# Attention scores of both heads from 64-row parts, a new order of a tile's steps, and the MoE down product by token

**Profiler page.** The page is one execution under the profiler, slowest core; times in us unless marked ns, Lnnn a source line. Parts: engine busy times, 40 slices in busy tenths (PEclk is TensorE's granted clock), DMA queues, the critical chain, the costliest instruction groups (busy, mean ns, idle before and its releaser), DMA issues.

```text
span 772.2 us, 15054 instructions
## 1 busy us (share of the span) xinstructions
PE 740.7 (96%) x5636; PEld 585.7 (76%) x5636; DVE 524.8 (68%) x1296; ACT 503.2 (65%) x966; POOL 72.0 (9%) x134
## 2 busy tenths in 40 slices
PE   7899999999999999999999999989999999999995
PEld 4677778877887887788788778868776776666663
DVE  5557666486666657666766765676559868877764
ACT  2576697678758777976877697669825554444432
POOL 1001000000100010001101000011001111010001
PEclk9999999999999999999999999999999999999998
DMA  5906004202500330150024006200053254444550
GB/s 152 261 22 145 1 2 115 50 2 49 130 2 2 81 85 5 30 137 28 3 55 110 2 12 141 96 15 14 1 111 76 51 139 97 98 102 106 124 126 27
DMA packets 29352, 54.09 MB, mean 70 GB/s; under 512 B 4192, under 2 KB 4832, under 8 KB 29280
## 3 DMA queue, kind: packets, MB, share of 16 engines
q1 hardware_dynamic: 29280, 53.13, 28.3%
HBM read 25.59 MB, written 2.36 MB: 36 GB/s over the span
## 4 chain that ended last, share of the span: by engine, by line
PE 84%; ACT 6%; DVE 4%; issue 3%; DMA 1%; POOL 1%; SPq 0%; DVEq 0%; POOLq 0%; ACTq 0%
PE sc L375 13%; PE sc L534 12%; PE ob L558 8%; PE mcb L458 8%; PE ob L387 7%; PE tb L398 7%; PE tb L387 7%; PE ob L398 6%; PE mcb L452 6%; PE mab L419 3%; ACT prob L616 3%; PE mcb L440 2%; PE mab L423 1%; ACT pt L608 1%; PE mcb L445 1%
## 5 line engine op out<-in xcount | busy, mean ns | idle before, releaser
L784 DVE TENSOR_REDUCE nmax<-sc 128x1 f32<-128x1024 f32 x128 | 155.7, 1218 | 124.9 <-PE sc L375 119.1
L616 ACT ACTIVATE prob<-sc,nmax 128x1024 f32<-128x1024 f32 x128 | 144.6, 1129 | 15.9 <-DVE nmax L784 15.9
L375 PE MATMUL sc<-kst,qst 128*128 128x512 f32 x496 | 146.3, 417 | 0.0
L608 ACT COPY pt<-ob 128x512 f32<-128x512 f32 x128 | 76.1, 594 | 63.3 <-PE ob L387 62.7
L534 PE MATMUL sc<-kst,qst 128*128 128x512 f32 x256 | 104.6, 490 | 0.0
L375 PEld LDWEIGHTS sc<-kst,qst 128*128 128x128 f32 x496 | 84.6, 191 | 11.0
L387 PE MATMUL ob<-ident,prob 128*128 128x128 f32 x512 | 79.8, 279 | 8.4 <-ACT att L622 4.6
L387 PE MATMUL tb<-ident,prob 128*128 128x128 f32 x512 | 80.0, 279 | 6.0 <-ACT prob L616 3.0
L608 ACT COPY pt<-tb 128x512 f32<-128x512 f32 x128 | 75.9, 593 | 14.7 <-PE tb L387 14.7
L534 PEld LDWEIGHTS sc<-kst,qst 128*128 128x128 f32 x256 | 48.0, 188 | 35.2 <-issue 29.5
L387 PEld LDWEIGHTS ob<-ident,prob 128*128 128x128 f32 x512 | 57.0, 141 | 21.6 <-ACT prob L616 8.0
(11 more groups left out here) (130 smaller groups left out, 1086.5 us busy)
## 6 DMA issues: line engine op xcount, KB each, us to landing
qst<-parts SPq DMA_DIRECT2D x56, 256.0 KB, 4.7
kst<-parts SPq DMA_DIRECT2D x64, 128.0 KB, 2.3
wb<-wrow SPq DMA_DIRECT2D x32, 256.0 KB, 4.8
prob<-wrow SPq DMA_DIRECT2D x32, 256.0 KB, 6.7
xn<-x_in SPq DMA_DIRECT2D x8, 256.0 KB, 6.6
out<-pt SPq DMA_DIRECT2D x8, 256.0 KB, 6.8
x<-x_in SPq DMA_DIRECT2D x3, 512.0 KB, 6.7
cw<-c_w SPq DMA_DIRECT2D x2, 515.0 KB, 5.0
```

Source lines behind the costliest of these rows:

```text
L375: last = nc.tensor.matmul(sc[h][:, kh * HALF:(kh + 1) * HALF], qst[par][h][:, low, qt * P:(qt + 1) * P], kst[par][h][:, kh * HALF:(kh + 1) ...
L608: nc.scalar.copy(ptile(n, u // HEADS)[:, h, 4 * fill:4 * fill + 4, :], pvbank(k)[:].rearrange("p (k c) -> p k c", c=P)).then_inc(pv_draine ...
L616: nc.scalar.activation(prob[h][:], sc[h][:], ACT.Exp, bias=nmax[:, u % 4:u % 4 + 1], accum_out=rowsum[:, par, u:u + 1]).then_inc(exp_done, 1)
L784: nc.vector.tensor_reduce(nmax[:, u % 4:u % 4 + 1], sc[h][:], AX.X, ALU.max, negate=True).then_inc(max_done, 1)
```

**Timings so far.**

| what | value |
|---|---|
| median of three runs | 773.59 us |
| the profiled execution: its own time | 774.02 us |
| the profiled execution: its span | 772.2 us, mean granted clock 0.993 |
| PE busy | 740.7 us (96%) |
| PEld (weight load) busy | 585.7 us (76%) |
| DVE busy | 524.8 us (68%) |
| ACT busy | 503.2 us (65%) |
| chain that ended last | PE 84%, ACT 6%, DVE 4%, issue 3% |
| one row maximum of the scores on DVE (L784), 128 of them | 1218 ns |
| one exponential on ACT (L616), 128 of them | 1129 ns |
| copy of the down sum after the last MoE tile on ACT (L757), from the chain | 0.59 us |
| all time that PE waited for another engine's row, summed over the list of waits | 19.6 us |

**Reference program.**

```python
q = (xl @ wq + bq).reshape(b_, s_, NH, DPH)      # NH = 2, DPH = 64; k and v likewise, then rotary on q and k
probs = jax.nn.softmax(jnp.einsum('bqhd,bkhd->bhqk', q, k), axis=-1)
att = jnp.einsum('bhqk,bkhd->bqhd', probs, v).reshape(b_, s_, h_)
x = x + att @ wo                                 # then the MLP
...
h = _silu_and_mul(xt @ w13_e.T)                  # for each of 16 experts
y = y + c_e[:, None] * (h @ w2_e.T)
...
y = y + _silu_and_mul(xt @ w13_s.T) @ w2_s.T
```

**Modification.** The stacked tensors and the DMAs that fill them go away. ScalarE and VectorE write the parts of q and k straight into `qk`, in which both heads lie in their own 64 rows, and the scores of a tile are 12 matmuls of 64 rows, the two heads in turn, for both heads at once, where they were 8 matmuls of 128 rows in two groups. Block 0 had this form already for its first two tiles (`direct_scores`). The scores of the next tile now come ahead of the transposes of the second unit of a tile, the product with v comes at odd units, and ScalarE and VectorE take both exponentials and both maxima of the next tile in the odd unit. In the MoE each down product is 4 matmuls with 128 tokens as the weights, which put tokens in rows, so that copy, transposes and one bank change fall away; `ybank` is `tb` and `ob` in turn. The last MoE tile is finished and stored in two halves. Some warm-up matmuls at the start are placed and counted differently.

```diff
-    return BLOCK_FILLS * n + 2 * u + half + (u + 1) // 2 - (1 if (n, u) > (0, 0) else 0)
+    return BLOCK_FILLS * n + 5 * (u // 2) + 2 * (u % 2) + half - (1 if (n, u // 2) > (0, 0) else 0)
 
 
 def o_fill(n, t):
 
-    return BLOCK_FILLS * BLOCKS - 1 if n * TILES + t == PV_TILES - 1 else BLOCK_FILLS * n + 5 * (t + 1) + 1
+    return BLOCK_FILLS * BLOCKS - 1 if n * TILES + t == PV_TILES - 1 else BLOCK_FILLS * n + 5 * (t + 1) + 3
...
-        parts = [sb(f"parts{i}", [P, 2, HALF], F32R) for i in range(2)]
-
-        qst = [[sb(f"qst{p}{h}", [P, 2, SEQ], F32R) for h in range(HEADS)] for p in range(2)]
-        kst = [[sb(f"kst{p}{h}", [P, SEQ], F32R) for h in range(HEADS)] for p in range(2)]
+        xlow = [sb(f"xlow{i}", [P, HALF], F32R) for i in range(2)]
+
+        qk = [[sb(f"qk{p}{i}", [P, 2, SEQ], F32R) for i in range(2)] for p in range(2)]
...
-        ybank, mbank = ob, mab
+        ybank, mbank = (tb, ob), mab
...
-            def stack(n, par, i):
-
-                cols = slice(i % 2 * HALF, (i % 2 + 1) * HALF)
-                sp.wait_ge(lo_done, QK * n + i + 1)
-                after(sp, scores_ready, UNITS * (n - 1))
-                for h in range(HEADS):
-                    for low in range(2):
-                        src, to = parts_of(n, i)[h * DH:(h + 1) * DH], slice(low * DH, (low + 1) * DH)
-                        if i < 2:
-                            src, dst = src[:, low, :], kst[par][h][to, cols]
-                        else:
-                            dst = qst[par][h][to, :, cols]
-                        sp.dma_start(dst.bitcast(F32), src.bitcast(F32)).then_inc(stacked[i], 16)
...
-            def direct_scores(t):
+                    nc.tensor.matmul(bank, zeros[:, 0:P], zeros[:], start=True, stop=True)
+
+            def scores(n, par, t):
 
                 if t == 0:
-                    pe.wait_ge(lo_done, 3)
-                else:
-                    pe.wait_ge(exp_done, 2 * t)
+                    pe.wait_ge(lo_done, QK * n + 3)
+                if t == TILES // 2:
+                    pe.wait_ge(lo_done, QK * (n + 1))
+                after(pe, exp_done, UNITS * n + HEADS * t)
                 for kh in range(2):
                     for ql, kl in ((0, 0), (1, 0), (0, 1)):
                         for h in range(HEADS):
                             rows = slice(h * DH, (h + 1) * DH)
-                            last = nc.tensor.matmul(sc[h][:, kh * HALF:(kh + 1) * HALF], xl2r[rows, ql, t * P:(t + 1) * P],
-                                                    parts[kh][rows, kl, :], start=(ql, kl) == (0, 0), stop=kl == 1)
+                            last = nc.tensor.matmul(sc[h][:, kh * HALF:(kh + 1) * HALF], qk[par][0][rows, ql, t * P:(t + 1) * P],
+                                                    qk[par][1][rows, kl, kh * HALF:(kh + 1) * HALF], start=(ql, kl) == (0, 0), stop=kl == 1)
                             if kh == 1 and kl == 1:
                                 last.then_inc(scores_ready, 1)
-
-            def scores(n, par, u):
-
-                h, qt, unit = u % HEADS, u // HEADS, UNITS * n + u
-                if u == (DIRECT if n == 0 else 0):
-                    for i in range(3):
-                        pe.wait_ge(stacked[i], stacked_by(n + 1))
-                if u == UNITS // 2:
-                    pe.wait_ge(stacked[3], stacked_by(n + 1))
-
-                for low in range(2):
-                    for kh in range(2):
-                        last = nc.tensor.matmul(sc[h][:, kh * HALF:(kh + 1) * HALF], qst[par][h][:, low, qt * P:(qt + 1) * P],
-                                                kst[par][h][:, kh * HALF:(kh + 1) * HALF], start=low == 0, stop=low == 1)
-                last.then_inc(scores_ready, 1)
...
+                    if u % 2 == 1 and u + 1 < UNITS:
+                        scores(n, par, u // 2 + 1)
+                    elif u % 2 == 1 and has_a:
+                        scores(n + 1, 1 - par, 0)
                     transpose_probs(n, u, 0)
                     transpose_probs(n, u, 1)
-                    if n == 0 and u + 2 < DIRECT:
-                        if u % 2 == 1:
-                            direct_scores(u // 2 + 1)
-                            warm_up(8)
-                    elif u + 2 < UNITS:
-                        scores(n, par, u + 2)
-                    elif has_a:
-                        scores(n + 1, 1 - par, u + 2 - UNITS)
+                    if n == 0 and u == 1:
+                        pe.wait_ge(proj_drained, A_FILLS)
+                        warm_up(6, mcb[:])
...
-                    if u >= 2 and u % 2 == 0:
+                    if u >= 3 and u % 2 == 1:
                         attend(n, par, u // 2 - 1)
-                    elif u == 0 and has_c:
+                    elif u == 1 and has_c:
                         attend(n - 1, 1 - par, TILES - 1)
...
-                nc.tensor.matmul(ybank[:], w2e[:, p, :] if p < PAIRS else w2s[:], hx[s], start=p == 0,
-                                 stop=p == PAIRS).then_inc(down_done, 1)
-
-            def finish(g):
-
-                pe.wait_ge(yt_done, g + 1)
-                if g + 2 < MTILES:
-                    pe.wait_ge(m_read, 3 * (g + 2) + 2)
-                else:
-                    pe.wait_ge(m_read, 3 * MTILES)
                 for t in range(HT):
-                    last = nc.tensor.transpose(mbank[:, t * P:(t + 1) * P], yt[:, t * P:(t + 1) * P], ident[:])
-                last.then_inc(f_filled, 1)
+                    last = nc.tensor.matmul(ybank[g % 2][:, t * P:(t + 1) * P], hx[s][:, t * P:(t + 1) * P],
+                                            w2e[:, p, :] if p < PAIRS else w2s[:], start=(p, t) == (0, 0), stop=(p, t) == (PAIRS, HT - 1),
+                                            skip_group_check=True)
+                last.then_inc(down_done, 1)
...
+            def exps_ahead(n, par, u, has_a):
+                if u < UNITS:
+                    exps(n, par, u)
+                elif has_a:
+                    exps(n + 1, 1 - par, u - UNITS)
+
             def iteration(n, par, has_a, has_c):
                 for u in range(UNITS):
+                    copy_probs(n, u, 0)
+                    if u == N2 and has_c:
+                        norm2_full(n - 1, 1)
+                    copy_probs(n, u, 1)
+                    if u % 2 == 1:
+                        exps_ahead(n, par, u + 1, has_a)
+                    if has_a and 0 <= u - A_QKV - 1 < QK:
+                        round_hi(n + 1, u - A_QKV - 1)
                     if u >= 3 and u % 2 == 1:
                         copy_attention(n, u // 2 - 1)
                     elif u == 1 and has_c:
                         copy_attention(n - 1, TILES - 1)
-                    copy_probs(n, u, 0)
-                    if u == N2 and has_c:
-                        norm2_full(n - 1, 1)
-                    if u + 1 < UNITS:
-                        exps(n, par, u + 1)
-                    elif has_a:
-                        exps(n + 1, 1 - par, u + 1 - UNITS)
-                    if has_a and 0 <= u - A_QKV - 1 < QK:
-                        round_hi(n + 1, u - A_QKV - 1)
-                    copy_probs(n, u, 1)
+                    if u % 2 == 1:
+                        exps_ahead(n, par, u + 2, has_a)
...
-            def sum_out(g):
-                act.wait_ge(down_done, STAGES * (g + 1))
-                after(act, f_filled, g)
-                nc.scalar.copy(yt[:], ybank[:]).then_inc(yt_done, 1)
...
+            def maxes_ahead(n, u, has_a):
+                if u < UNITS:
+                    maxes(n, u)
+                elif has_a:
+                    maxes(n + 1, u - UNITS)
+
             def iteration(n, par, has_a, has_c):
                 for u in range(UNITS):
+                    if u % 2 == 1:
+                        maxes_ahead(n, u + 1, has_a)
...
-                    if u + 2 < UNITS:
-                        maxes(n, u + 2)
-                    elif has_a:
-                        maxes(n + 1, u + 2 - UNITS)
+                    if u % 2 == 1:
+                        maxes_ahead(n, u + 2, has_a)
...
-                    nc.vector.tensor_tensor(z2[:], mbank[:].rearrange("p (t f) -> p t f", t=HT), xt[g % 3][:], ALU.add).then_inc(f_read, 1)
+                    nc.vector.tensor_tensor(z2[:], ybank[g % 2][:].rearrange("p (t f) -> p t f", t=HT), xt[g % 3][:], ALU.add).then_inc(f_read, 1)
...
-            for part in range(3):
-                finish(MTILES - 1, (MTILES - 1) % 2, part)
-            normalise_last()
+            for half in range(2):
+                finish_last(half)
+            for half in range(2):
```

More of the change, by code:

```diff
@@ L68 @@
 ROUTES = 8
-DIRECT = 4
 PV_TILES = BLOCKS * TILES
@@ L110, in program @@
         qkf = [sb(f"qkf{i}", [P, HALF]) for i in range(2)]
-        parts = [sb(f"parts{i}", [P, 2, HALF], F32R) for i in range(2)]
-        qst = [[sb(f"qst{p}{h}", [P, 2, SEQ], F32R) for h in range(HEADS)] for p in range(2)]
```

(107 more changed lines are left out.)

15 lines of the change are left out of this document (2 added, 13 removed).

**Forecast.** The prediction took TensorE to bound the kernel in mid-attention and summed 773.6 - 26.7 (scores) + 1 - 3 (MoE) - 1.8 (end) + 7 (waits) to about 750 us. It forecast 751 us, 741 to 767 in 8 of 10 cases.

**After the run.** New time over old: 1.119, so slower.

The new kernel takes 865.73 us (median of four runs, 860.92 to 869.03) where the one before takes 773.41 us: 1.119 times as long, 95% interval 1.1155 to 1.122. The profiled execution took 862.58 us, its span is 860.8 us.

A forecast was written before the change was run, and what follows sets the result against it.

The forecast's parts named there:

- What leaves PE's queue leaves the time, as long as the other engines keep up.: Mid-attention: TensorE, busy 87.99 of 90 us, bounds the kernel, so work taken off it shortens the time if other engines follow.
- I take 7 us for that: Attention: allowance of 7 us for TensorE waiting about 1 us in one or two tiles in eight.
- one loop, from scores over two maxima and an exponential to the next scores: Attention: both heads' banks refill at once; two maxima and the second exponential take 3.6 us of a tile's about 8.9 us.
- work of a projection and a norm between the two maxima: VectorE's odd units: a projection, a norm and a GELU put some 3 us between the maxima; TensorE may wait about 1 us.
- 0.43 us less for each of 62 tiles, 26.7 us.: Attention scores: the direct form takes 1.59 us a tile for both heads, the stacked form 2.02 us.
- The MoE.: MoE chain: 144 four-matmul down products at about 0.44 us against 0.43 add 1 us; seven inner transpose groups leaving save 3 us.
- the end from the start of the last silu: End of the MoE: copy and transposes go away, 1.3 us less, and finishing in halves saves perhaps 0.5 us more.
- The way to the other side: ScalarE and VectorE, in fixed order, make TensorE wait 0.6 us every tile, 38 us in all: about 781 us; chance of slower 0.07.

**Why the prediction was wrong.**

The prediction said 751 us, faster, in a range of 741 to 767; the time is 865.73 us. The main cause is the new order of steps, above all on ScalarE and VectorE, and not anything that was added to an engine's work: TensorE is the one engine that was short of time, and it now waits for PSUM banks that are emptied late. With the new order alone on all three engines, and the old scores and the old MoE, the kernel took 852.6 us; with three groups of instructions moved on ScalarE and VectorE in the new kernel it took 790.3 us.

- **"What leaves PE's queue leaves the time, as long as the other engines keep up."** The condition failed, and busy shares couldn't show it. In mid-attention ScalarE was busy for 66.83 of 90 us and had room; in the new kernel it is at 58.43 and is late all the same. What counts is which instruction stands ahead of an evacuation. The MLP stage has one bank, and its next product can't start before ScalarE has read the last. Before, ScalarE did this right behind the copies of the probabilities. After, it stands behind the copy of the attention product, which TensorE is still making (ScalarE idled 0.86 us for it in the step looked at), and behind an exponential of 1.1 us. With these evacuations put first the kernel took 811.7 us, 54 us less than the changed kernel; with only the exponential put behind them 837.9 us, 28 us less.
- **"I take 7 us for that", the waits.** This is the term that failed. The prediction followed one loop, from scores over two maxima and an exponential to the next scores, and found 3.6 us in a tile of 8.9 us (a block of 69.0 us makes it 8.6). That this loop has room was right: the scores waited only 2.3 us in all. But the waits of all kinds rose from 23.3 to 101.2 us, 77.9 us more, because the same two engines' queues also empty the banks of the two woven stages, the projections and the MLP, which were not followed. In each block 1.0 us of waiting became 11.3 us.
- **The clock, which the sum doesn't have.** TensorE's mean granted clock fell from 0.993 to 0.983. (1 - clock) times the span is 14.6 us instead of 5.4 us, so by this estimate some 9 of the 92 us are the clock. The falls come behind the wait near the start of each block, which is itself a wait of the new order.
- **VectorE's order.** The prediction did expect work of a projection and a norm between the two maxima to hurt the scores. It hurts the other way round: the first maximum, which waits for the scores, stands ahead of the projections' evacuations (13.2 us of waits), and a norm and half of the attention output stand ahead of the maxima near a block's start, so that an exponential comes late (17.4 us in seven waits). Putting the maximum behind the projections' evacuations, and the norm and that half of the output behind the maxima, on top of the move on ScalarE took another 21 us, to 790.3 us.
- **"0.43 us less for each of 62 tiles, 26.7 us."** The twelve matmuls do take 1.59 us. But the saving was taken against stacked scores in their old order, one head at a time. Back to back, in the new order, two heads of stacked scores take 1.94 us, and the transposes behind a 64-row group are 0.06 us later than behind a 128-row one (0.49 against 0.43 us for four), so the form is worth 0.29 us a tile there. In the new order with the three groups moved, the kernels with either form took 790.3 and 789.9 us: TensorE waits 4.3 us in a block with the 64-row form and 3.0 us with the stacked one. That is 1.3 of the 2.3 us that the form should save in eight tiles; where the rest went is not shown.
- **The MoE.** The prediction read 0.86 us for two rows as two down products. They are one: the 64 products with the experts' weights left 128 rows. So both sides were priced at half: a stage's product went from 0.86 to 0.89 us. It hardly matters: from the first silu to the last it took 195.6 us before and 196.3 us after, where 2 us less was said (TensorE also waits 1.9 us there for the routing weights, which it did not before), and the end from the start of the last silu fell from 12.3 to 9.8 us, 2.5 us less where 1.8 was said.
- **The way to the other side** named in the prediction, ScalarE and VectorE in their fixed order making PE wait in every tile, is what happened. It was given 0.6 us a tile and about 781 us; 11.3 us in a block of eight tiles is 1.4 us, and a block takes 12.9 us more in all (81.9 against 69.0 us).

The Trainium skill, "TensorEngine Tiling (Array Packing)", PSUM Bottleneck, says that tiling speeds up TensorE but not the evacuation of PSUM. That is not what made this kernel slow: with the old 128-row scores in the new order TensorE waited 81.8 us as well, for the place of the evacuations in the queues and not for the engines' load. Where the two forms ran in the same mended order, the trace agrees: the scores were shorter (1.59 against 1.94 us) and the waits in a block longer (4.3 against 3.0 us).

What stays open: the last 17 us between 790.3 us and the kernel before. TensorE's waits there still sum to 46.5 us against 23.3 us, the largest being 9.4 us for the copy of the attention product, 6.0 us for the MLP's norm and 5.5 and 5.1 us for evacuations of the MLP's bank; no run took them away one by one. No run had the new order on TensorE alone either, so what share of the 17 us is TensorE's own order is not known.

**What to carry to other kernels.**

Before a reorder is priced, list for each single-buffered bank who empties it, what stands ahead of that instruction in its engine's queue before and after, and whether anything there waits for work that the producer has yet to do. An engine at 65% busy can hold up one at 98%, and it shows in none of the busy shares. An instruction moved ahead of several evacuations costs at whichever of them is put last: with only the copy of the attention product put behind the MLP's evacuations, and the exponential still ahead, this kernel took 880.6 us, 15 us more than without the move. So an evacuation that frees the only bank goes first and the work that has slack goes behind it.

**What the runs showed of the hardware.**

**The clock.** In the new kernel the wait near each block's start (2.36 us in the block shown, 3.2 us at most) is followed by a fall of the clock. Windows of the new kernel; the granted clock stands behind the busy times of the five engines:

```profile
255.00:259.00 4.00, 1.64 (x21) 1.40 (x17) 3.88 (x9) 2.24 (x4) 0.00 (x0) 0.99 0.01 4
259.00:262.00 3.00, 3.00 (x16) 2.27 (x16) 0.00 (x0) 2.55 (x6) 0.00 (x0) 0.50 0.00 0
```

TensorE's rows in that stretch of the timeline:

```profile
258.02 0.65 PE L340 MATMUL ob<-ident,prob 128*128 128x128 f32 x4 [2.36 <-ACT prob L557]
...
259.99 2.70 PE L327 MATMUL sc<-qk 64*128 64x512 f32 x12
262.63 0.66 PE L340 MATMUL ob<-ident,prob 128*128 128x128 f32 x4
```

TensorE was busy for 1.64 of the 4 us before. At 0.50, the lower level of 1.2 GHz, the twelve matmuls of the scores took 2.64 us to the next group instead of 1.59 us. Such a fall came once in every block (mean clock 0.983). Not every wait there was followed by one: with the old scores in the new order TensorE waited 1.74 us at the same place, was busy for 2.26 of 4 us, and the granted clock in the 3 us behind it stayed at 1.00. With the norm and half of the attention output moved behind the maxima and that wait gone, the falls inside attention went from one in a block to two in all, and the mean clock to 0.994.

**Two heads in the array at once.** Twelve matmuls of 64 rows and 512 columns start within 1.59 us, 0.13 us each, where eight of 128 rows take 1.94 us, 0.24 us each. The first transposes behind them took 0.49 us to the next group, behind the 128-row form 0.43 us (medians over more than 50 tiles of each). The Trainium skill, "TensorEngine Tiling (Array Packing)", Key Properties, says that changing the tiling mode drains TensorE. These 0.06 us a tile fit that, and no run separated the change of mode from other causes.
